# A transformer block in split 16-bit products: the last pass of each product on all 128 rows, and the second feed-forward product on 16-bit halves

### What does this kernel compute?

```python
# x (64, 256, 320), ctx_768 (64, 77, 192); 20 heads of 16; FF_IN = 1280
h1 = _ln(x, n1_g, n1_b)
x = _attn(h1, h1, q1, k1, v1, o1_w, o1_b, heads) + x
h2 = _ln(x, n2_g, n2_b)
x = _attn(h2, context, q2, k2, v2, o2_w, o2_b, heads) + x
h3 = _ln(x, n3_g, n3_b)
proj = h3 @ ff_w1 + ff_b1
a, g = jnp.split(proj, 2, axis=-1)
ff = a * jax.nn.gelu(g, approximate=False) @ ff_w2 + ff_b2
return ff + x
```

### What does the change do?

The last high-by-low pass of each split product takes all 128 rows of the last slice in place of 64 (the added rows of the activations hold their low halves, and the weights' low half is there repeated). The halves of the second feed-forward product, `w2_h`, `w2_l`, `ff_h` and `ff_l`, become float16; the prologue works out two more scales for them on the chip, from the largest magnitude of `ff_w2`, of the biases and of the column norms of the scaled `ff_w1`.

```diff
-        w2_h, w2_l = sb("w2_h", [P, NM, D], f32r), sb("w2_l", [P, NM, D], f32r)
+        w2_h, w2_l = sb("w2_h", [P, NM, D], f16), sb("w2_l", [P, NM, D], f16)
...
-        ff_h, ff_l = sb("ff_h", [P, 2, N], f32r), sb("ff_l", [P, 2, N], f32r)
+        ff_h, ff_l = sb("ff_h", [P, 2, N], f16), sb("ff_l", [P, 2, N], f16)
...
-            return pairs + [(xh[:, full], wh[:, full]), (xh[0:64, full], wl[0:64, full])]
+            return pairs + [(xh[:, full], wh[:, full]), (xh[:, full], wl[:, full])]
...
-        CHUNKS = [("ctx",) + c for c in CTXCH] + [("max",) + m for m in MATS]
+        CHUNKS = [("ctx",) + c for c in CTXCH] + [("w2max",) + c for c in W2CH] + [("max",) + m for m in MATS]
...
         # GpSimd, prologue
+            for n in range(NPRE, N1):
+                if is_w1(n):
+                    k = w1_before(n)
+                    pool.wait_ge(scaled.sem, scaled.at(0, times_scaled(n + 1)))
+                    if k >= 2:
+                        pool.wait_ge(norm_done.sem, norm_done.at(0, k - 1))
+                    w = tmp[n % 2][:, 0:3 * CW]
+                    nc.gpsimd.tensor_tensor(sq[k % 2], w, w, ALU.mult).then_inc(squared.sem, 1)
...
-                nc.gpsimd.tensor_tensor(ff_l[:, m % 2], ff_g[:, m % 2], ff_h[:, m % 2].bitcast(f32),
+                nc.gpsimd.tensor_tensor(ff_l[:, m % 2], ff_g[:, m % 2], ff_h[:, m % 2],
                                         ALU.subtract).then_inc(ffl_done.sem, 1)
...
         # ScalarE, prologue
+                if n >= 2 and is_w1(n - 2):
+                    act.wait_ge(squared.sem, squared.at(0, w1_before(n - 1)))
...
-                    last = nc.scalar.activation(dst[:, 0:ch[2] * D], buf[:, 0:ch[2] * D], ACT.Copy)
+                    last = nc.scalar.activation(dst[:, 0:ch[2] * D], buf[:, 0:ch[2] * D], ACT.Copy,
+                                                scale=sc[:, S_W2:S_W2 + 1])
...
         # TensorE, prologue
+                if is_w1(n):
+                    k = w1_before(n)
+                    pe.wait_ge(squared.sem, squared.at(0, k + 1))
+                    w = sq[k % 2].rearrange("p (s c) -> p s c", s=3)
+                    for u in range(2):
+                        for s in range(3):
+                            rows = P if s < 2 else 64
+                            last = mm(ps[:, 4, 2 * k + u:2 * k + u + 1], w[0:rows, s, u * P:(u + 1) * P],
+                                      ones[0:rows, 0:1], start=(s == 0), stop=(s == 2))
+                    last.then_inc(norm_done.sem, 1)
...
         # VectorE, prologue: 8 more small operations in a row for the scales S_A and D4
+                if ch[0] == "w2max":
+                    V.tensor_reduce(mx[:, MXCOL[n]:MXCOL[n] + 1], stage_buf(n)[:, 0:ch[2] * D], AX.X, ALU.max,
+                                    apply_absolute_value=True).then_inc(stage_used.sem, 1)
+                    continue
...
-                V.scalar_tensor_tensor(out_sb[:], ps[:, 6:8, 0:D], sc[:, D3:D3 + 1], xb3[:],
+                V.scalar_tensor_tensor(out_sb[:], ps[:, 6:8, 0:D], sc[:, D4:D4 + 1], xb3[:],
                                        ALU.mult, ALU.add).then_inc(out_ready.sem, 1)
```

More of the change, by code:

```diff
@@ L41 @@
 NSTAGE = 3
+NMAX = 10
 STW = 3 * D
@@ L74, in xattn_block @@
         w1_h, w1_l = sb("w1_h", [P, 3, 2 * FF], f16), sb("w1_l", [P, 3, 2 * FF], f16)
-        w2_h, w2_l = sb("w2_h", [P, NM, D], f32r), sb("w2_l", [P, NM, D], f32r)
+        w2_h, w2_l = sb("w2_h", [P, NM, D], f16), sb("w2_l", [P, NM, D], f16)
         ident = sb("ident", [P, P], f32)
         sel = sb("sel", [NC * H, NC, 3 * P], bf16)
-        ones = sb("ones", [8, P], f32)
-        gs = sb("gs", [P, 3, 3], f32)
+        ones = sb("ones", [P, P], f32)
+        gs = sb("gs", [P, 4, 3], f32)
         gb = sb("gb", [P, 6, 3], f32)
@@ L85, in xattn_block @@
         mx = sb("mx", [P, 40], f32)
[L86 to L89, removed]
+        mxm = sb("mxm", [P, NMAX], f32)
+        mxr, mxd = sb("mxr", [NMAX, 4], f32), sb("mxd", [NMAX, NMAX], f32)
+        rp = sb("rp", [P, NMAX], f32)
+        sc = sb("sc", [P, 20], f32)
         c_quarter = sb("c_quarter", [NC * H, NC], f32)
@@ L144, in xattn_block @@
         ps_pv, ps_t0 = [ps_f1, ps[:, 4, :]], ps[:, 4:6, :].rearrange("p a b -> p (a b)")
-        (S_QKV, S_Q2, S_W1, S_KV2, S_CTX, S_O1, S_O2, E1, E2, D1, D2, D3, T0, T1, T2) = range(15)
+        (S_QKV, S_Q2, S_W1, S_KV2, S_CTX, S_O1, S_O2, S_W2, V_B, V_N,
+         S_A, E1, E2, D1, D2, D3, D4, T0, T1, T2) = range(20)
         x_loaded, c_loaded = Event("x_loaded", 16), Event("c_loaded", 32)
@@ L286, in xattn_block @@
                 "v2": (wkv2_h, wkv2_l, D), "o2_w": (wo2_h, wo2_l, 0), "o1_w": (wo1_h, wo1_l, 0)}
-        CHUNKS = [("ctx",) + c for c in CTXCH] + [("max",) + m for m in MATS]
+        CHUNKS = [("ctx",) + c for c in CTXCH] + [("w2max",) + c for c in W2CH] + [("max",) + m for m in MATS]
+        NPRE = len(CTXCH) + len(W2CH)
         CHUNKS += [("cut",) + m for m in MATS] + [("w2",) + c for c in W2CH]
-        N1 = len(CTXCH) + len(MATS)
+        N1 = NPRE + len(MATS)
         staged, vec_loaded = [Event(f"staged{k}", 16) for k in range(NSTAGE)], Event("vec_loaded", 16)
@@ L294, in xattn_block, with is_w1, w1_before @@
         scales_ready = Event("scales_ready", 1)
+        squared, norm_done = Event("squared", 1), Event("norm_done", 1)
+        sq = [x[:].rearrange("p a b -> p (a b)") for x in (xhat0, xhat12)]
+        def is_w1(n):
+            return CHUNKS[n][0] == "max" and CHUNKS[n][5] == S_W1
+        def w1_before(n):
+            return sum(1 for k in range(n) if is_w1(k))
         tmp = [stage[:, (NSTAGE + k) * STW:(NSTAGE + k + 1) * STW] for k in range(2)]
@@ L307, in chunk_dmas @@
                          t["ctx_768"][b:b + nb].rearrange("b j c -> j b c"))]
-            if ch[0] == "w2":
+            if ch[0] in ("w2", "w2max"):
                 _, s, ns = ch
@@ L347, in xattn_block @@
         MXCOL, MXGROUPS, col = {}, [], 0
-        for scale in (S_QKV, S_Q2, S_W1, S_KV2, S_CTX, S_O1, S_O2):
+        for scale in (S_QKV, S_Q2, S_W1, S_KV2, S_CTX, S_O1, S_O2, S_W2, V_B, V_N):
             first = col
             for n in range(N1):
-                if (scale == S_CTX) if CHUNKS[n][0] == "ctx" else (CHUNKS[n][5] == scale):
+                kind = CHUNKS[n][0]
+                if scale == (S_CTX if kind == "ctx" else S_W2 if kind == "w2max" else CHUNKS[n][5]):
                     MXCOL[n], col = col, col + 1
@@ L354, in xattn_block @@
                 MXCOL["qk" if scale == S_QKV else "q2"], col = col, col + 1
+            if scale == V_B:
+                MXCOL["cv"], MXCOL["b1"], col = col, col + 1, col + 2
+            if scale == V_N:
+                MXCOL["norm"], col = col, col + 1
             MXGROUPS.append((first, col))
@@ L567, in _ @@
             act.wait_ge(vec_loaded.sem, 16 * NVEC_LOADS)
-            for n in range(len(CTXCH), len(CHUNKS)):
+            for n in range(NPRE, len(CHUNKS)):
                 ch = CHUNKS[n]
@@ L587, in _ @@
                         for s in range(ns):
-                            g_ap = gb[:, 2 * ln, s:s + 1] if ch[0] == "max" else gs[:, ln, s:s + 1]
+                            row = 3 if name == "ff_w1" and ch[2] < FF else ln
+                            g_ap = gb[:, 2 * ln, s:s + 1] if ch[0] == "max" else gs[:, row, s:s + 1]
                             last = nc.scalar.activation(dst[:, s * cw:(s + 1) * cw], buf[:, s * cw:(s + 1) * cw],
@@ L726, in _ @@
             pe.wait_ge(vec_loaded.sem, 16 * NVEC_LOADS)
-            for n in range(len(CTXCH), len(CTXCH) + LNMATS):
+            for n in range(NPRE, NPRE + LNMATS):
                 _, _, _, cw, ln, _ = CHUNKS[n]
@@ L746, in _ @@
             pe.wait_ge(maxima.sem, maxima.at(0, 1))
-            mm(ps[0:8, 2, 0:P], mxm[:], ident[:], start=True, stop=True).then_inc(pro_pe.sem, 1)
+            mm(ps[0:NMAX, 2, 0:P], mxm[:], ident[:], start=True, stop=True).then_inc(pro_pe.sem, 1)
             pe.wait_ge(maxima.sem, maxima.at(0, 2))
-            mm(ps[:, 3, 0:8], ones[:], mxd[:], start=True, stop=True).then_inc(pro_pe.sem, 1)
+            mm(ps[:, 3, 0:NMAX], ones[0:NMAX, :], mxd[:], start=True, stop=True).then_inc(pro_pe.sem, 1)
             pe.wait_ge(pro.sem, pro.at(0, PRO_DONE))
@@ L1077, in _ @@
                 ch = CHUNKS[n]
-                if n == len(CTXCH):
+                if n == NPRE:
                     dve.wait_ge(vec_loaded.sem, 16 * NVEC_LOADS)
@@ L1092, in _ @@
                     src = tmp[n % 2][:, 0:ns * cw]
-                    dve.wait_ge(pro_pe.sem, pro_pe.at(0, n - len(CTXCH) + 1))
+                    dve.wait_ge(pro_pe.sem, pro_pe.at(0, n - NPRE + 1))
                 if n == N1 - 1:
@@ L1097, in _ @@
                 red.then_inc(stage_used.sem, 1)
-                if n == len(CTXCH) + LNMATS - 1:
+                if n == NPRE + LNMATS - 1:
                     V.tensor_copy(cvec[:, 0:C_V + 2], ps[:, 0, 0:C_V + 2])
@@ L1112, in _ @@
                     link(last)
```

(35 more changed lines are left out.)

### Where does the old version spend its time?

The page is one execution under the profiler, slowest core; times in us unless marked ns, Lnnn a source line. Parts: engine busy times, 40 slices in busy tenths (PEclk is TensorE's granted clock), DMA queues, the critical chain, the costliest instruction groups (busy, mean ns, idle before and its releaser), DMA issues.

```text
span 5203.8 us, 129417 instructions
## 1 busy us (share of the span) xinstructions
PE 4841.8 (93%) x45770; PEld 3073.4 (59%) x45770; DVE 3510.5 (67%) x7300; ACT 2292.2 (44%) x3354; POOL 1130.3 (22%) x1285
## 2 busy tenths in 40 slices
PE   3489999999999999999999999999999999999998
PEld 3246665666665666566666666566556566656665
DVE  4667766676666676676766676667667667667662
ACT  2234444444444444444444444444444444444443
POOL 0012221222222222222222222222222222222222
PEclk9789999999999999999999999999999999999999
DMA  4211121121121111112112112112111112111210
GB/s 128 67 40 43 42 45 38 40 46 40 37 46 41 39 44 42 38 44 45 40 41 44 40 39 46 40 38 45 42 38 44 42 38 46 42 39 42 45 36 16
DMA packets 439625, 227.44 MB, mean 44 GB/s; under 512 B 145715, under 2 KB 439557, under 8 KB 439559
## 3 DMA queue, kind: packets, MB, share of 16 engines
q1 hardware_dynamic: 439559, 226.55, 19.3%
HBM read 47.23 MB, written 20.97 MB: 13 GB/s over the span
## 4 chain that ended last, share of the span: by engine, by line
PE 86%; DVE 7%; issue 4%; DMA 1%; ACT 1%; SPq 1%; DVEq 0%; POOL 0%; POOLq 0%; ACTq 0%
PE ps L770 51%; PE ps L966 13%; PE ps L881 7%; PE ps L810 3%; PE ps L764 3%; DVE m_q L1283 2%; PE ps L847 2%; PE ps L857 2%; PE ps L892 2%; PE ps L838 2%; PE ps L830 2%; DVE o_raw L1239 1%; PE ps L734 1%; DVE al L1211 1%; DVE qk_h L1222 1%
## 5 line engine op out<-in xcount | busy, mean ns | idle before, releaser
L524 POOL TENSOR_TENSOR ff_l<-ff_g,ff_h 128x256 fp32r<-128x256 f32 x640 | 469.8, 734 | 3003.8 <-ACT ff_h L673 2996.2
L770 PE MATMUL ps<-ah,w_h 128*128 128x256 f16 x3840 | 1060.2, 276 | 8.6 <-DVE ff_g L1320 2.4
L770 PE MATMUL ps<-ah,w_l 128*128 128x256 f16 (+1 forms) x3840 | 1056.5, 275 | 0.0
L664 ACT ACTIVATE ff_g<-ps,cvec,sc 128x256 f32<-128x256 f32 x640 | 362.4, 566 | 1360.0 <-PE ps L770 1360.0
L1275 DVE TENSOR_REDUCE m_q<-ps 128x4 f32<-128x1024 f32 x640 | 763.8, 1220 | 218.2 <-PE ps L810 218.1
L641 ACT ACTIVATE probs<-ps,sc 128x1024 f32<-128x1024 f32 x640 | 684.4, 1112 | 323.9 <-PE ps L847 323.8
L770 PE MATMUL ps<-al,w_h 128*128 128x256 f16 x2560 | 698.4, 273 | 0.0
L1320 DVE SCALAR_TENSOR_TENSOR ff_g<-ps,cvec,ff_g 128x256 f32<-128x256 f32 x640 | 310.0, 484 | 402.7 <-ACT ff_g L664 397.0
L770 PEld LDWEIGHTS ps<-ah,w_l 128*128 128x128 f16 (+1 forms) x3840 | 369.2, 96 | 299.6 <-issue 269.8
L770 PEld LDWEIGHTS ps<-ah,w_h 128*128 128x128 f16 x3840 | 373.6, 97 | 246.0 <-issue 77.3
L966 PE MATMUL ps<-w_h,ff_h 128*128 128x320 f32 x1280 | 461.6, 361 | 2.7 <-POOL ff_l L524 2.7
(11 more groups left out here) (162 smaller groups left out, 8997.4 us busy)
## 6 DMA issues: line engine op xcount, KB each, us to landing
o_c<-o_raw SPq DMA_DIRECT2D x128, 192.0 KB, 3.6
x_in<-in_x SPq DMA_DIRECT2D x64, 320.0 KB, 2.9
out<-out_sb SPq DMA_DIRECT2D x64, 320.0 KB, 2.3
o_c<-o_raw SPq DMA_DIRECT2D x128, 128.0 KB, 3.6
q<-qk_h SPq DMA_DIRECT2D x256, 48.0 KB, 2.0
k<-qk_h SPq DMA_DIRECT2D x256, 48.0 KB, 2.0
q<-q_h SPq DMA_DIRECT2D x256, 48.0 KB, 2.0
q<-qk_h SPq DMA_DIRECT2D x256, 32.0 KB, 1.9
```

Of the source, the lines that this page charges most:

```text
L524: nc.gpsimd.tensor_tensor(ff_l[:, m % 2], ff_g[:, m % 2], ff_h[:, m % 2].bitcast(f32), ALU.subtract).then_inc(ffl_done.sem, 1)
L664: nc.scalar.activation(ff_g[:, m % 2], ps_f1[:, N:2 * N], ACT.Gelu, scale=sc[:, D3:D3 + 1], bias=cvec[:, C_W1 + NM + m:C_W1 + NM + m + 1]) ...
L770: last = mm(dst, lhs, rhs, start=(n == 0), stop=(n == len(pairs) - 1))
```

### How long did it take before?

| | before |
|---|---|
| time, median of 3 executions | 5203.11 us (5201.62 to 5208.17) |
| the profiled execution: span, its only time on record | 5203.8 us |
| PE busy | 4841.8 us, 93% of the span |
| DVE busy | 3510.5 us, 67% |
| ACT busy | 2292.2 us, 44% |
| POOL busy | 1130.3 us, 22% |
| chain of work that ended last | PE 86%, DVE 7%, issue 4% |
| mean granted TensorE clock | 0.972 of full speed |
| first matmul of the main loop at | 164.2 us |

### Did it help?

The edit saved 7.3% of the run time.

| | before | after |
|---|---|---|
| time, median | 5204.57 us (5201.62 to 5208.17) | 4824.32 us (4823.81 to 4832.06) |
| ratio after to before | | 0.9272, 95% interval 0.9259 to 0.9285 |
| span of the profiled execution | 5203.8 us | 4822.9 us |
| PE busy | 4841.8 us, 93% | 4387.2 us, 91% |
| DVE busy | 3510.5 us, 67% | 3518.8 us, 73% |

What follows compares the result with a forecast made beforehand. The prediction took TensorE, busy for 93% of the span, to bound the kernel. It summed 5203 - 563 (edges and float16 halves) + 64 (waits) + 20 (prologue) = 4724 us and predicted 4725 us, range 4640 to 4860 us.

Steps and rivals of the forecast that it cites:

- the edges: Row-count changes around 64-row passes: both removed for 34 of 38 products, one for 4, 7.2 us a step.
- the float16 halves: Second feed-forward product: six passes fall from 1.07 to about 0.91 us, 1.6 us a step for ten tiles.
- new waits: VectorE chains coming due, at the next ff1's release and beside the first tiles: 1 us a step lost, 64 us.
- VectorE's product that releases the next ff1: In the feed-forward tiles: had 0.62 us to spare in a period that shrinks by about 0.56 us.
- The prologue: Before the main loop: four loads, ten squares on GpSimd and a chain of small operations add 20 us.
- The rival: TensorE's gaps stay at the accumulator's end, halves win nothing: about 5225 us; chance of slower by over 0.2%: 0.01.

### Why was the prediction right, and where it was too large?

**What the time came from.** The main cause is the removed changes of TensorE's tile shape (rows and columns of the array that a pass uses) around the last pass of each product. With that one line alone the kernel took 4794.1 us, 410 us less than before; the whole change took 4824.3 us, 380 us less. The prediction said 4725 us, 479 us less: the direction and the mechanism were right, the size was a quarter too large.

For each step it counted 7.2 us for the edges (the longer distances ahead of and behind a 64-row pass) and 1.6 us for the float16 halves, and took off 1.0 us for new waits, 7.8 us in all. In the steps at full clock TensorE's rows show about 6.3, 1.7 and 1.2 us, and 0.1 us more for the transposes: a step fell from 76.05 to 69.41 us, by 6.6 us. The mean over all images fell by 6.4 us; the small rest lies in the steps with a stretch at the lower clock and in the short first and last steps.

**The edges.** The prediction read from the trace that matmuls on 128 rows start 0.11 us apart and that a 64-row pass costs 0.20 us ahead of it and 0.21 us behind it, and put that down to the change of rows. The runs show it: with the 64-row passes merely moved next to one another in each ff1 tile, same passes, same columns, the kernel took 5027.5 us in place of 5204.0 us, and two neighbouring 64-row passes start 0.12 us apart. The Trainium skill, page TensorEngine Tiling (Array Packing), section Key Properties, says that "Changing tiling mode (not just tile) drains the TensorE"; by that rule the trace agrees, at about 0.1 us for each change.

The prediction gave 34 of the 38 products of a step both edges and four, which are followed by work on 63 or 64 rows, one edge. This is the step that was most too large. By distances from start to start in the steps at full clock, the 20 products of ff1 gave 4.1 us as forecast, but the other 18 products 2.2 us where 3.2 us was forecast: the context products 0.64, the output projections 0.50, the cross queries 0.42, queries and keys 0.31, the values 0.09, and about 0.25 with the scores around them. Queries and keys were put at 0.9 us. Four of their five products are followed by work on tiles of 32 columns, so a change remains behind them; a change of columns alone, from 128 to 64, also takes 0.20 us in the cross queries of the trace after (2393.39 to 2393.59 us).

Three of the four products followed by 63 or 64 rows lost where a gain of 0.1 us was forecast. TensorE's timeline at the last output projection, before:

```profile
2534.70 0.31 PE L770 MATMUL ps<-wo_l,o_h 64*128 64x320 f16 x1
2534.71 0.52 PE L810 MATMUL ps<-k,q 63*128 63x256 f16 x4
```

and after:

```profile
2384.49 0.30 PE L810 MATMUL ps<-wo_l,o_h 128*128 128x320 f16 x1
2384.72 0.40 PE L850 MATMUL ps<-k,q 63*128 63x256 f16 x4
```

The 64-row pass let the next one start 0.01 us behind it; the 128-row pass that replaced it takes 0.23 us. With the edge ahead of it gone (0.23 to 0.14 us), the change costs 0.13 us here. What has to be compared is the whole tile shape of both neighbours, and which shape follows.

**The float16 halves.** The 1.6 us a step for the second feed-forward product arrived in TensorE's rows: six passes fell from 1.07 to 0.91 us, 1.7 us for the ten tiles with the new wait behind one of them set apart. With the halves and without the 128-row passes an image takes 1.88 us less, and the kernel 5119.3 us. On top of the 128-row passes, though, the halves are worth nothing: an image takes 69.62 us with and without them. Behind the 64-row pass that ends ff1 the second float32 pass started 0.46 us later, behind a 128-row pass it starts 0.26 us later, so the 128-row line speeds up the float32 product by itself: a tile's ff1 and second product then cost only 0.07 us more in float32 than in float16, 0.7 us for ten. Longer waits of TensorE for VectorE took about 0.4 us of that, and more time at a lower clock (mean granted clock 0.968 against 0.973) what was left. The forecast sum was not wrong for this; what it did not see is that one line alone would bring all of it.

**The waits.** The prediction took off 1.0 us a step, and feared VectorE's product that releases the next ff1. VectorE kept 0.30 us to spare ahead of that product, and TensorE's passes waited for it 8.9 us in the whole execution. The waits came elsewhere, 0.68 us ahead of the product that spreads the cross-attention's reciprocals and about 0.55 us ahead of the next image's first scores, both for VectorE. With the chain of reciprocals shortened by two subtractions the first of them vanished and the kernel took 4767.8 us. So the sort of loss was forecast, its place was not, and its size was about a fifth too small.

**The prologue.** It was put at 20 us more and took 36 us: the first projection starts at 200.4 us in place of 164.2 us. The four added loads cost about 7 us. The squares on GpSimd, which were forecast, are hidden; the column norms, which were not counted, are matmuls with 128 columns of float32 weights for one output column, and they doubled TensorE's time for each of ten chunks, from 2.92 to 5.81 us. Of the 36 us, 21.5 us are left at the first output, since the first steps are already shorter. With the halves earning nothing in the loop, this is why the whole change is 30 us slower than its one line.

**The rival.** The strongest way to end slower was that the gaps belong to the end of an accumulation. It fell: all accumulations end where they did, and the gaps went.

### What carries over to other kernels?

Read TensorE's time from start to start, and where a distance doubles, compare the tile shapes of the two neighbours: making them equal, or putting equal ones side by side, needs no more passes or columns and gave 7.8% and 3.4% here. By the rows here a short pass that is followed by work on as few rows is better left as it is, though no run tried that alone. Do not add the gains of two edits that touch the same boundary; time each alone and both together, and drop the one that earns nothing in company. Price every new operation of a prologue on the engine that already bounds it.

### What did the runs show of the hardware that was not expected?

Float32 passes of 320 columns in a row of 128-row passes start 0.147 us apart, hardly more than the 0.136 us of float16 ones, although a weight load of 128 columns takes 187 ns in float32 and 98 ns in float16: a load starts a pass ahead (at 2549.16 us in the trace before, its pass at 2549.30 us) and so hides behind the running one. The Trainium skill, page TensorE: Matmul & The Clock Gate, section Weight-path perf modes — Fast Weight Load (FWL) and DoubleRow, says that the fast weight load is off for float32, and the two durations agree with it.

In part of the steps the granted clock fell to its lower level, 1.2 GHz, behind the idle time at the end of a step, where TensorE waits for VectorE to write the output. The profile's table by stretch of the kernel after (stretch, length, busy us and instructions of PE, PEld, DVE, ACT and POOL, granted clock, DMA) shows the same part of two steps:

```profile
2419.70:2422.90 3.20, 3.01 (x38) 1.59 (x30) 1.70 (x4) 1.39 (x2) 0.00 (x0) 0.50 0.00 0
2350.00:2353.20 3.20, 2.77 (x58) 1.61 (x50) 2.52 (x5) 2.05 (x3) 0.00 (x0) 1.00 0.00 0
```

Steps of the kernel after take 69.4, 70.5 or 71.7 us, the longer ones with such a stretch in them. TensorE had waited about 1.0 us for the output in both of these steps, so why only one of them fell is left open.
